# Attention scores and products by head pairs in plain fp32 instead of split fp32r parts

## What was changed

The scores of two heads are computed together with plain fp32 operands: head h of a pair lies on partitions 64h to 64h + 63 of q and k and goes to a PSUM bank of its own. The products with v of a pair are written to partitions 0 to 63 and 64 to 127 of one PSUM region, the bank ps_p that the projections also use. The fp32r parts, their copies and their subtractions are gone; one engine copies each result out of PSUM (VectorE q, k and the output, ScalarE v and the probabilities). Scores, maxima, exponentials and normalisations of both heads of a pair stand at one place of the schedule, the prelude of the next sequence comes earlier for VectorE, and the normalised input has a tile of its own.

```diff
-        za = ha
+        za = sb("za", [P, TT, DIM])
...
-        qk = sb("qk", [P, 3, 3, TOK], F32R)
-        v = sb("v", [P, 2, TT, GH, 2, DH], F32R)
-        neg_max = sb("neg_max", [P, 2, TT])
-        row_sum = sb("row_sum", [P, 2, TT])
-        row_rec = sb("row_rec", [P, 2, TT])
-        probs = sb("probs", [P, 2, TT, TOK])
-        probs_t = sb("probs_t", [P, 2, 2, TT, TOK], F32R)
+        qk = sb("qk", [P, 2, 2, TOK])
+        v = sb("v", [P, 2, TT, GH * DH])
+        neg_max = sb("neg_max", [P, 2, 2, TT])
+        row_sum = sb("row_sum", [P, 2, 2, TT])
+        row_rec = sb("row_rec", [P, 2, 2, TT])
+        probs = sb("probs", [P, 2, 2, TT, TOK])
+        probs_t = sb("probs_t", [P, 2, TT, TOK])
...
-        ps_s = ctx.enter_context(nc.psum_tensor("ps_s", [P, 512], F32))
+        ps_s = ctx.enter_context(nc.psum_tensor("ps_s", [P, 2, 512], F32))
         ps_t = ctx.enter_context(nc.psum_tensor("ps_t", [P, 512], F32))
-        ps_o = ctx.enter_context(nc.psum_tensor("ps_o", [P, 512], F32))
         ps_p = ctx.enter_context(nc.psum_tensor("ps_p", [P, 512], F32))
...
             def prelude(i):
+                if later(i):
+                    pe.wait_ge(o_copied, (i - 1) * PAIRS + 6)
                 pe.wait_ge(za_ready, i + 1)
-                if later(i):
-                    pe.wait_ge(proj_copied, i * NPROJ)
-                turn(ps_p[:].rearrange("p (a b) -> p a b", a=2), za).then_inc(za_turned, 1)
...
+            def proj_qk(k, i):
+                if k == 0:
                     pe.wait_ge(ha_ready, i + 1)
+                elif k == 1:
+                    if later(i):
+                        pe.wait_ge(o_copied, (i - 1) * PAIRS + 7)
+                    else:
+                        pe.wait_ge(qk_copied, 1)
+                elif k == 2:
+                    if later(i):
+                        pe.wait_ge(o_copied, i * PAIRS)
+                    else:
+                        pe.wait_ge(v_copied, 1)
                 else:
+                    pe.wait_ge(o_copied, i * PAIRS + k - 2)
+                for c in range(2):
+                    for kk in range(DC):
+                        last = mm(bank_p[:, c, :], w["wqkv"][:, kk, c * INNER + k * P:c * INNER + k * P + P],
+                                  ha[:, kk, :], start=(kk == 0), stop=(kk == 1))
+                last.then_inc(qk_projected, 1)
+            def proj_v(g, i):
+                pe.wait_ge(qk_copied, i * PAIRS + 2 * g + 2)
+                to_tokens(bank_p, ha, w["wqkv"][:, :, 2 * INNER + g * 256:2 * INNER + (g + 1) * 256]).then_inc(v_projected, 1)
...
+            def scores(k, i):
+                pe.wait_ge(qk_copied, i * PAIRS + k + 1)
+                if k or later(i):
+                    pe.wait_ge(probs_ready, i * HEADS + 2 * k)
                 for tt in range(TT):
-                    cut = slice(tt * P, tt * P + P)
-                    mm(ps_s[:, tt * TOK:(tt + 1) * TOK], h[0:DH, 0, cut], h[0:DH, 1, :], start=True, stop=False)
-                    last = mm(ps_s[:, tt * TOK:(tt + 1) * TOK], h[:, 0, cut], h[:, 2, :], start=False, stop=True)
+                    for h in range(2):
+                        r = slice(h * DH, h * DH + DH)
+                        last = mm(ps_s[:, h, tt * TOK:(tt + 1) * TOK], qk[r, k % 2, 0, tt * P:tt * P + P], qk[r, k % 2, 1, :],
+                                  start=True, stop=True)
                 last.then_inc(scored, 1)
...
-                    for part in range(2):
-                        for kt in range(TT):
-                            last = mm(ps_o[:, hd % 2 * TOK:(hd % 2 + 1) * TOK], v[:, grp % 2, kt, hd % GH].rearrange("p a b -> p (a b)"),
-                                      probs_t[:, hd % 2, part, kt, :], start=(part + kt == 0), stop=(part + kt == 2))
...
+            def weigh(k, i, pre):
+                g = k // 2
+                if k % 2 == 0:
+                    pe.wait_ge(v_copied, i * GROUPS + g + 1)
+                if k == 6 and not pre or k == 7 and not pre:
+                    pe.wait_ge(o_copied, i * PAIRS + k)
+                elif k == 7:
+                    pe.wait_ge(v_copied, (i + 1) * GROUPS + 1)
+                elif k % 2 == 1:
+                    pe.wait_ge(v_copied, i * GROUPS + g + 2)
+                else:
+                    pe.wait_ge(qk_copied, i * PAIRS + k + 3)
+                pe.wait_ge(probs_copied, i * HEADS + 2 * k + 2)
+                for kt in range(TT):
+                    for h in range(2):
+                        d0 = (2 * k + h) % GH * DH
+                        last = mm(ps_p[h * DH:(h + 1) * DH, 0:TOK], v[:, g % 2, kt, d0:d0 + DH], probs_t[:, h, kt, :],
+                                  start=(kt == 0), stop=(kt == 1))
                 last.then_inc(weighted, 1)
...
                 for hd in range(HEADS):
+                    k = hd // 2
                     if front:
                         turn_probs(hd, i)
-                        if hd + 1 < HEADS:
-                            scores(hd + 1, i)
-                        elif pre:
+                        if hd % 2 == 0 and k + 1 < PAIRS:
+                            scores(k + 1, i)
+                        elif hd % 2 == 0 and pre:
                             scores(0, i + 1)
                     run_mid(hd + 1)
                     if front:
-                        if hd % 2 == 1 and (hd + 3) // 2 < PAIRS:
-                            proj("qk", (hd + 3) // 2, i)
-                        if hd == 15 and pre:
-                            proj("v", 0, i + 1)
+                        if hd % 2 == 0 and k + 2 < PAIRS:
+                            proj_qk(k + 2, i)
+                        elif hd % 2 == 0 and pre:
+                            proj_qk(k + 2 - PAIRS, i + 1)
                         if hd % 2 == 1:
-                            weigh(hd // 2, i)
-                        if hd % 4 == 2 and hd // 4 + 1 < GROUPS:
-                            proj("v", hd // 4 + 1, i)
-                        if hd == 13 and pre:
-                            prelude(i + 1)
-                        if hd == 14 and pre:
-                            proj("qk", 0, i + 1)
+                            weigh(k, i, pre)
...
                     run_back(hd + 1)
+                    if front:
+                        if hd % 4 == 2 and k // 2 + 1 < GROUPS:
+                            proj_v(k // 2 + 1, i)
+                        elif hd % 4 == 2 and pre:
+                            proj_v(0, i + 1)
+                        if hd == 11 and pre:
+                            prelude(i + 1)
...
                     pe.wait_ge(rest_w_in, 16 * (len(WEIGHTS) - 1))
             prelude(0)
-            proj("qk", 0, 0)
...
+            def copy_v(g, i):
+                act.wait_ge(v_projected, i * GROUPS + g + 1)
+                go(v[:, g % 2], bank_p, ACT.Copy).then_inc(v_copied, 1)
...
+            def copy_probs(hd, i):
+                go(probs_t[:, hd % 2], ps_t[:].rearrange("p (a b) -> p a b", a=2), ACT.Copy).then_inc(probs_copied, 1)
...
                 for hd in range(HEADS):
+                    k = hd // 2
                     if front:
-                        if hd == 0:
-                            copy_proj("qk", 1, i)
-                        high_probs(hd, i)
-                        if hd + 1 < HEADS:
-                            exps(hd + 1, i)
-                        elif pre:
+                        copy_probs(hd, i)
+                        if hd % 2 == 0 and k + 1 < PAIRS:
+                            exps(hd + 2, i)
+                            exps(hd + 3, i)
+                        elif hd % 2 == 0 and pre:
                             exps(0, i + 1)
+                            exps(1, i + 1)
...
+            def maxes(k, i):
+                dve.wait_ge(scored, i * PAIRS + k + 1)
+                for h in range(2):
+                    V.tensor_reduce(neg_max[:, k % 2, h, :], ps_s[:, h, :].rearrange("p (a b) -> p a b", a=2), AX.X, ALU.max,
+                                    negate=True).then_inc(max_ready, 1)
...
-            def low_probs(hd, i):
-                dve.wait_ge(probs_high, i * HEADS + hd + 1)
-                tt_(probs_t[:, hd % 2, 1], ps_t[:].rearrange("p (a b) -> p a b", a=2), probs_t[:, hd % 2, 0].bitcast(F32),
-                    ALU.subtract).then_inc(probs_copied, 1)
...
+            def copy_qk(k, i):
+                dve.wait_ge(qk_projected, i * PAIRS + k + 1)
+                V.tensor_copy(qk[:, k % 2], bank_p).then_inc(qk_copied, 1)
+            def copy_o(k, i):
+                if k == 0 and later(i):
+                    dve.wait_ge(pe_mid, step_at(PE_MID, "attn_proj", i - 1))
+                dve.wait_ge(weighted, i * PAIRS + k + 1)
+                V.tensor_copy(o_t[:, k, :], ps_p[:, 0:TOK]).then_inc(o_copied, 1)
...
                 for hd in range(HEADS):
+                    k = hd // 2
                     if front:
-                        if hd == 0:
-                            low_proj("qk", 1, i)
```

(116 more changed lines are left out.)

38 lines of the change are left out of this document (11 added, 27 removed).

## What the kernel has to compute

```python
h = modulate(layernorm(x), shift, scale)
q, k, v = jnp.split(h @ W_qkv, 3, axis=-1)           # 16 heads x 64
attn = jnp.einsum('bqhd,bkhd->bhqk', q, k) * 64 ** -0.5
attn = jax.nn.softmax(attn, axis=-1)
out = jnp.einsum('bhqk,bkhd->bqhd', attn, v).reshape(Bq, Tq, 1024)
x = x + g_msa * (out @ W_out + b_out)
# ... the feed-forward part, then a graph attention, a linear attention
# and a one-head attention with its own feed-forward part
```

## The kernel as it stood

| | |
|---|---|
| time, median of 3 runs (lowest, highest) | 5119.75 us (5118.85, 5121.55) |
| span of the profiled execution | 5124.5 us |
| instructions | 70,779 |
| TensorE matmuls busy | 4529.3 us, 88% of the span |
| TensorE weight loads busy (beside matmuls) | 3732.1 us, 73% |
| VectorE busy | 3352.9 us, 65% |
| ScalarE busy | 2540.5 us, 50% |
| GpSimd busy | 558.9 us, 11% |
| mean granted TensorE clock | 0.921 |
| chain that ended last | PE 50%, DVE 22%, ACT 14%, issue 12% |
| DMA | 67.57 MB, 13 GB/s |

### One profiled run, no edit

One profiled execution on the slowest core, in us unless ns is written; L12 is line 12 of the kernel. 1 busy time (PEld: TensorE's weight loads), 2 busy tenths in 40 slices (PEclk: granted clock), 3 DMA queues, 4 the chain that ended last, 5 costly groups with the idle time before them and its releaser, 6 DMA issues.

```text
span 5124.5 us, 70779 instructions
## 1 busy us (share of the span) xinstructions
PE 4529.3 (88%) x22492; PEld 3732.1 (73%) x22492; DVE 3352.9 (65%) x7820; ACT 2540.5 (50%) x6407; POOL 558.9 (11%) x806
## 2 busy tenths in 40 slices
PE   6888898998899898899898889898889898889886
PEld 4677777777777777777777777777777777777774
DVE  3566766666766666766666776666776666776642
ACT  2554555555555555555555555555555455555431
POOL 0001110111110111110111110111110111110110
PEclk8899999999999999999999999999999999999987
DMA  4000000000000000000000000000000000000000
GB/s 150 4 10 13 9 10 5 12 12 12 9 10 5 12 12 12 9 10 5 12 12 12 9 10 5 12 12 12 9 10 5 12 12 12 9 10 5 10 9 5
DMA packets 33338, 67.57 MB, mean 13 GB/s; under 512 B 4192, under 2 KB 12384, under 8 KB 32384
## 3 DMA queue, kind: packets, MB, share of 16 engines
q1 hardware_dynamic: 33152, 65.81, 4.1%
HBM read 57.31 MB, written 8.49 MB: 13 GB/s over the span
## 4 chain that ended last, share of the span: by engine, by line
PE 50%; DVE 22%; ACT 14%; issue 12%; POOL 1%; DVEq 0%; DMA 0%; ACTq 0%; POOLq 0%; SPq 0%
PE ps_m L392 5%; PE ps_b L400 5%; PE ps_p L392 4%; PE ps_b L409 4%; ACT probs L778 4%; PE ps_b L392 4%; PE ps_m L409 3%; PE ps_s L443 3%; PE ps_s L444 3%; DVE neg_max L1065 3%; PE ps_p L431 3%; PE ps_t L384 3%; PE ps_m L400 2%; PE ps_m L557 2%; ACT qk L768 2%
## 5 line engine op out<-in xcount | busy, mean ns | idle before, releaser
L778 ACT ACTIVATE probs<-ps_s,neg_max 128x256 f32<-128x256 f32 x1024 | 476.2, 471 | 1054.3 <-DVE neg_max L1065 1051.8
L1065 DVE TENSOR_REDUCE neg_max<-ps_s 128x2 f32<-128x512 f32 x512 | 349.5, 683 | 418.8 <-PE ps_s L444 412.8
L431 PE MATMUL ps_p<-ha,w_wqkv 128*128 128x256 f32 x2048 | 497.9, 387 | 2.8 <-DVE v L1092 1.7
L784 ACT ACTIVATE probs_t<-ps_t 128x512 fp32r<-128x512 f32 x512 | 304.6, 595 | 361.4 <-PE ps_t L384 359.6
L384 PE MATMUL ps_b<-masks,tmp_back 128*128 128x128 f32 x768 | 138.8, 310 | 322.8 <-DVE tmp_back L1042 277.0
L443 PE MATMUL ps_s<-qk 64*128 64x256 f32 x1024 | 412.1, 402 | 10.5 <-DVE qk L1088 10.5
L384 PE MATMUL ps_t<-masks,probs 128*128 128x128 f32 x2048 | 345.3, 295 | 83.6 <-DVE probs L1073 81.6
L431 PEld LDWEIGHTS ps_p<-ha,w_wqkv 128*128 128x128 f32 x2048 | 381.0, 194 | 48.2 <-DVE v L1092 1.9
L444 PE MATMUL ps_s<-qk 128*128 128x256 f32 x1024 | 411.3, 402 | 0.0
L1087 DVE TENSOR_TENSOR qk<-ps_p,qk 64x256 fp32r<-64x256 f32 x512 | 216.5, 423 | 297.6 <-ACT qk L769 276.3
L768 ACT ACTIVATE qk<-ps_p 64x512 fp32r<-64x512 f32 x512 | 302.2, 590 | 170.8 <-PE ps_p L431 167.7
(11 more groups left out here) (205 smaller groups left out, 9038.0 us busy)
## 6 DMA issues: line engine op xcount, KB each, us to landing
adj<-in_adj SPq DMA_DIRECT2D x32, 440.0 KB, 4.3
xa<-in_x SPq DMA_DIRECT2D x32, 256.0 KB, 2.6
mod_rows<-mod_rows_scratch SPq DMA_DIRECT2D x32, 256.0 KB, 3.7
out<-tmp_back SPq DMA_DIRECT2D x32, 256.0 KB, 2.1
w_w<-in_w SPq DMA_DIRECT2D x4, 1024.0 KB, 10.9
g_msa<-mod_rows_scratch SPq DMA_DIRECT2D x32, 128.0 KB, 2.9
cond_row<-in_cond SPq DMA_DIRECT2D x32, 128.0 KB, 3.4
tmp<-in_w_mod SPq DMA_DIRECT2D x13, 256.0 KB, 2.7
```

What stands on the lines that cost most here:

```text
L431: last = mm(bank_p[:, c, :], w["wqkv"][:, kk, c * INNER + k * P:c * INNER + k * P + P], ha[:, kk, :], start=(kk == 0), stop=(kk == 1))
L778: last = go(probs[:, hd % 2, tt, :], ps_s[:, tt * TOK:(tt + 1) * TOK], ACT.Exp, bias=neg_max[:, hd % 2, tt:tt + 1], accum_out=row_sum[:, h ...
L1065: V.tensor_reduce(neg_max[:, hd % 2, :], ps_s[:].rearrange("p (a b) -> p a b", a=2), AX.X, ALU.max, negate=True).then_inc(max_ready, 1)
```

## Expected

TensorE was taken to set the pace, busy 270 of 300 us at clock 0.93. Saving 200 to 280 us of its work and 100 us of waits gave 4790 us, range 4650 to 5180.

## Timing with the edit

The edit saved 8.3% of the run time.

The kernel takes 4696.84 us (median of 4 runs, 4686.47 to 4709.48) against 5120.65 us before. The ratio is 0.9172, 95% interval 0.9153 to 0.9191: 424 us or 8.3% faster. The profiled execution took 4689.3 us, 435.2 us less than the one before.

A forecast was written before the change was run, and what follows sets the result against it.

The forecast's parts named there:

- 100 us of waits: TensorE's waits, about 16 us a batch: 3 us a batch counted as gained, 100 us in all.
- the work term: TensorE's scores and products with v: 6 to 9 us a batch saved, 200 to 280 us in 32 batches.
- Scores and products on halves, 200 to 280 us: Plain matmuls on array halves replace split ones: 29 us a batch down to 20 to 23, changes of shape included.
- changes of shape: TensorE switching between 64 and 128 rows: falls to four a pair, costing 3 to 5.4 us a batch.
- model of overlap: One matmul's second record runs beside the next's first: four matmuls need five record times, 1.08 us, 8.6 us a batch.
- fp32r products as 0.14 us apart: Products with v in the kernel before: eight fp32r matmuls took 1.13 us, 0.14 each, 9 us a batch.
- the 0.93 of the kernel before: Granted clock in mid-run, where TensorE is busy 270 of 300 us; no gain from it was counted.
- Relief of VectorE and ScalarE, 100 us: VectorE loses subtractions, ScalarE some 700 us; off the path except through TensorE's waits, 3 us a batch gained.
- The other side, 5240 us: Halves don't overlap: 27.6 plus 5.4 us replace 29, 4 us a batch more; slower by over 0.2% had chance 0.25.
- the main doubt: Whether two matmuls run at once on halves of the array; no row showed it.

## Afterwards

### Why the prediction was right, and where it was not

The prediction was 4790 us, in a range of 4650 to 5180; the time is 4697 us. It added 200 to 280 us of TensorE work saved and 100 us of waits. Direction and range held, and the work term was right. The waits as a whole were not relieved by 100 us but by 16, and the clock, which gave 162 us, was not in the sum; that the two misses partly cancelled is luck.

**The main cause.** Most of the gain of 424 us does not need shorter matmuls: with scores and products spread over the whole array again, so that TensorE had 4293 us of work at the full clock against 4251 before, the kernel was still 272 us faster than before. What is left to make these 272 us is the relief of VectorE and ScalarE and the new order of work, which act by shorter waits and less time at the low clock. A kernel with all of the plain arithmetic but the old order of work took 4892.8 us, 230 us less than before, with TensorE's work unchanged (4264 us): 172 us of it are waits and 78 clock. Leaving out VectorE's subtractions alone, with TensorE's instructions as they were, gave 203 us. The new order by pairs gave the next 160 us: with it, and the scores still one after another on the whole array, the kernel took 4733.0 us. Scores on two halves at once gave the last 36 us. In this ladder the products are on halves from the first step on.

**Scores and products on halves, 200 to 280 us.** The forecast said that 29 us of TensorE work a batch fall to 20 to 23. The work fell by 257 us in all, 8 us a batch, and the terms came out one by one: the scores went from 18.5 to 8.6 us a batch (foreseen 20 to 8.6), the products from 9.3 to 8.1 (9 to 8.6), and everything else grew by 3.0 where 3 to 5.4 were foreseen for changes of shape. But 8.6 was reached by a wrong model of overlap. It let only neighbours overlap, five record times for eight records, and the runs show two independent streams, four record times, with 0.2 us of changes of shape inside the group (1.06 us for a pair's scores, 1.01 for its products); the record time too many stood in for these 0.2 us. Issuing all of one half's matmuls first changed nothing (4703.6 us). Plain products were no gain for TensorE: alone in the kernel before they raised its work by 25 us. The forecast read fp32r products as 0.14 us apart; they stood 0.12 apart, with one 0.31 at the change of shape. More important, work is not time: with scores over the whole array the work grew by 128 us and the time by 36; with the products over it by 171 and 49; with both by 299 and 154. A fuller TensorE lost less time to low clock and to waits, until no more was left to win back.

**The clock, not counted.** This is the largest term that was missing. The mean granted clock rose from 0.921 to 0.970, and the matmul time lost to 1.2 GHz fell from 278 to 116 us, 162 us of the gain. The forecast took the 0.93 of the kernel before as a fact of the stretch. It went with a wait: in each batch (153.5 us from one such wait to the next, not 157) TensorE stood 8.5 us while VectorE worked through its queue, and the clock fell to 1.2 GHz about 2.2 us into that wait and stayed there 7.3 us past its end. These stretches cost 107 us in mid-run, 3.7 us a batch, and have no counterpart after. A shorter wait did not lower that price: where it was 5.2 us, without VectorE's subtractions and with all plain in the old order, the stretches that went with it cost 114 and 115 us. Of the kernels with a gap over 5 us in each batch none had a mean clock over 0.950; those in the new order have no gap over 3 us between the first and the last 0.3 ms, and none was under 0.963. That the gap brings the low clock down with it is read from where the stretches lie; no run took away the gap alone. The Trainium skill, "TensorE: Matmul & The Clock Gate", in the table "Why this matters for your kernels", advises against idle gaps in TensorE for this reason, and the trace agrees: 0.74 us of work in 9 us, then a clock of 0.81 in the next 20 us.

**Relief of VectorE and ScalarE, 100 us.** That relief shortens waits was right; the size was not, and where it went was not seen. In the old order VectorE's relief was worth 203 us. In the kernel after, 606 us of VectorE's work put back cost 109 us. Yet idle time as a whole fell by only 16 us, from 577 to 561: the wait for the normalised input of the fourth layer fell from 277 to 42 us, and the products took on waits of 138 us for the copies of the probabilities and 60 us for q and k on the bank that they now share. Relief is also not proportional: plain products alone freed 520 us of VectorE and gave 20 us. What ScalarE's relief is worth by itself was not tried.

**The other side, 5240 us.** It supposed that the halves don't overlap, and lay outside the stated range. With overlap taken away altogether the kernel took 4850.9 us, 272 us less than before. So the main doubt was put on the wrong term; the direction never hung on it.

**The order of work, not counted.** The forecast costed the instructions and not their new places. By pairs, the array changes its shape once a pair for the scores instead of at each matmul; scores of a head alone on 64 rows cost 1.06 us, those of a pair on the whole array 1.73, on halves 1.06. The step from the old order to the new, with scores on the whole array, took 142 us of work, 96 of them in the scores, and 145 us of lost clock, and gave back 122 us in idle time. How these 160 us divide between the pairs, the earlier prelude and the shared bank was not tried.

### What to carry to other kernels

When the page shows a granted clock under 1, find the idle gaps of TensorE at the low stretches and charge them twice: once for the wait (8.5 us here) and once for the slow matmuls behind it (3.7 us more). Count the changes of the array's shape and not only the columns: about 0.1 us on either side of a change here, which made a small fp32r matmul of 0.12 us cost 0.31, and a single head's scores as dear as a pair's. And test a gain of TensorE time by taking it away again in the finished kernel: here 299 us of work were worth 154.

### What the runs showed of the hardware

- Plain fp32 matmuls on two 64-row halves, writing to two PSUM banks, ran as two streams: starts 7 ns apart, each stream at 216 ns a record. So did those on two 64-column halves that write to one bank (starts 7 to 35 ns apart). The Trainium skill, "TensorEngine Tiling (Array Packing)", "Key Properties", says that tiles operate independently and that a change of mode drains the engine; the trace agrees with the first, and fits the second: about 0.1 us more for the last record ahead of a change of shape and 0.1 us for the first one behind it.
- The Trainium skill, "TensorE: Matmul & The Clock Gate", Part 3, says that matmuls start and end strictly in program order. A measurement here differs, and it decides: with all four records of one half ahead of the other half's in the program, eight took 1.07 us, which a start in program order, at 0.216 us between records of one half, does not allow. The records do not name their half, so their order is inferred from the code and from that time.
- fp32r matmuls of 256 columns stood 0.12 us apart in a row of eight and 0.31 us apart where 64 and 128 rows alternate.
